# The router of twelve units: per unit with the tokens as weights, or per four units with the router's matrix as weights

## What was changed

The router of units 0 to 11 is done for four units at once. It stands at units 6, 10 and 14, behind the sums: the router's matrix, padded to 32 columns, is the weight, loaded once in each of four column groups for each half of the 256 features, and the transposed tokens of one unit move through each group. So the logits of unit c lie with the experts along partitions 32c. ScalarE copies that 128 x 128 block, TensorE transposes it, and ScalarE copies the 16 used columns of each unit out. On VectorE, `less_max` of batches 0 to 2 moves from ahead of the unit's first product to behind `skip_term`, and a wait for the logits stands ahead of `skip_term`. Units 12 to 15 keep the old router.

```diff
--- before.py
+++ after.py
@@ -55,6 +55,8 @@
 TB = GT
 BATCHES = UNITS // TB
 ROUTE0 = 6
+TOGETHER = BATCHES - 1
+EW = 2 * E
 WARM_UP = 22
 WARM_ON = 10
 DEPTH = 4
@@ -87,7 +89,7 @@
         experts = sb("experts", [P, E, W13 + W2])
         ws13 = sb("ws13", [P, LB, 2, SW])
         ws2 = sb("ws2", [P, len(CHUNKS), L])
-        wg = sb("wg", [P, LB, E])
+        wg = sb("wg", [P, LB, EW])
         toep = sb("toep", [P, H, L])
         ctx_rep = sb("ctx_rep", [P, 2, HH, L])
 
@@ -103,6 +105,7 @@
         rows = sb("rows", [P, UNITS, ROW])
         xn_tr_all = sb("xn_tr_all", [P, UNITS, LB, P])
         logits = sb("logits", [P, UNITS, E])
+        by_row = sb("by_row", [P, P])
         ln1 = sb("ln1", [P, UNITS, 8])
         ln2 = sb("ln2", [P, UNITS, 8])
         eps = sb("eps", [P, 1])
@@ -188,6 +191,8 @@
         tr_ps = bank[6][:, 0:L].rearrange("p (b n) -> p b n", b=LB)
         xn_ps = bank[7][:, 0:L].rearrange("p (b n) -> p b n", b=LB)
         logit_ps = bank[7][:, 256:256 + E]
+        by_row_ps = bank[7][:, 256:256 + P]
+        turned_ps = bank[5][:, 384:384 + P]
         map_ps = [bank[7][0:1, at:at + TILES] for at in range(0, 5 * TILES, TILES)]
         rank_ps = [bank[i][:, at:at + NE].rearrange("p (t e) -> p t e", e=E) for i, at in
                    ((5, 256), (5, 256), (6, 0), (6, NE))]
@@ -213,6 +218,7 @@
         m2, q2, e2, p2, b2 = sem("mean2"), sem("square2"), sem("vareps2"), sem("rstd2"), sem("shift2")
         row_ready, xt_done, xnt_all = sem("row_ready"), sem("xt_done"), sem("xnt_all")
         logits_done, logits_ready = sem("logits_done"), sem("logits_ready")
+        four_done, four_taken, four_turned, four_ready = sem("four_done"), sem("four_taken"), sem("four_turned"), sem("four_ready")
         r = sem("route_step")
         counted, pad_ready, owners_ready, map_done = sem("counted"), sem("pad_ready"), sem("owners_ready"), sem("map_done")
         mx_sub, exp_done, sel_ready, rank_done, slots_ready, map_ready, placed = (
@@ -240,6 +246,10 @@
 
             part = v[:, q, :]
             return bass.AP(part.tensor, part.offset + P - 1, [list(part.ap[0]), [P, LB], [-1, P]])
+
+        def singly(u):
+
+            return u - TOGETHER * TB
 
         def at_least(eng, s, n):
 
@@ -507,8 +517,19 @@
                 nc.scalar.activation(xn_tr_all[:, u, :, :], xn_ps, ACT.Copy).then_inc(xnt_all, 1)
 
             def copy_logits(u):
-                act.wait_ge(logits_done, u + 1)
+                act.wait_ge(logits_done, singly(u) + 1)
                 nc.scalar.activation(logits[:, u, :], logit_ps, ACT.Copy).then_inc(logits_ready, 1)
+
+            def copy_four(b):
+
+                act.wait_ge(four_done, b + 1)
+                if b >= 1:
+                    act.wait_ge(four_turned, b)
+                nc.scalar.activation(by_row[:], by_row_ps, ACT.Copy).then_inc(four_taken, 1)
+                act.wait_ge(four_turned, b + 1)
+                nc.scalar.activation(logits[:, b * TB:(b + 1) * TB, :],
+                                     turned_ps.rearrange("p (t e) -> p t e", e=EW)[:, :, 0:E], ACT.Copy
+                                     ).then_inc(four_ready, 1)
 
             def exponentials(b):
 
@@ -525,10 +546,12 @@
                 if u >= 2:
                     shift2(u - 2)
                     norm2(u - 2)
-                if u >= 3:
+                if singly(u - 3) >= 0:
                     copy_logits(u - 3)
                 if u + 2 < UNITS:
                     moments1(u + 2)
+                if u >= ROUTE0 and (u - ROUTE0) % TB == 0:
+                    copy_four((u - ROUTE0) // TB)
                 if u >= 2:
                     copy_xn(u - 2)
                 if u >= 1:
@@ -815,7 +838,10 @@
             def less_max(b):
                 lg = logits[:, tiles_of(b), :]
                 mx = small(0, TB)
-                dve.wait_ge(logits_ready, (b + 1) * TB)
+                if b < TOGETHER:
+                    dve.wait_ge(four_ready, b + 1)
+                else:
+                    dve.wait_ge(logits_ready, TB)
                 then(nc.vector.tensor_reduce(mx, lg, AX_X, ALU.max))
                 nc.vector.tensor_tensor(te(0), lg, mx.unsqueeze(2).to_broadcast([P, TB, E]),
                                         ALU.subtract).then_inc(mx_sub, 1)
@@ -1056,7 +1082,6 @@
                 if b >= 0 and stage == 0:
                     if b >= 1:
                         places(b - 1)
-                    less_max(b)
                 if b >= 0 and stage == 1:
                     scores(b)
                 if b >= 0 and stage == 2:
@@ -1073,7 +1098,11 @@
                     slot_of_expert(b)
                 if u + 1 < UNITS:
                     kv_blocks(u + 1)
+                if b >= 0 and stage == 0:
+                    dve.wait_ge(four_ready, b + 1)
                 skip_term(u)
+                if b >= 0 and stage == 0:
+                    less_max(b)
                 if b >= 0 and stage == 1:
                     groups(b)
                 if b >= 0 and stage == 3:
@@ -1299,19 +1328,33 @@
                 pe.wait_ge(row_ready, u + 1)
                 if u >= 1:
                     pe.wait_ge(xnt_all, u)
-                    pe.wait_ge(logits_ready, u)
+                at_least(pe, logits_ready, singly(u))
                 for blk in range(LB):
                     last = nc.tensor.transpose(xn_ps[:, blk, :], rows[:, u, blk * P:(blk + 1) * P], ident[:])
                 last.then_inc(xt_done, 1)
 
             def router(u):
-                if u == 0:
-                    pe.wait_ge(wg_in, 16)
                 pe.wait_ge(xnt_all, u + 1)
                 for blk in range(LB):
-                    last = nc.tensor.matmul(logit_ps, xn_tr_all[:, u, blk, :], wg[:, blk, :],
+                    last = nc.tensor.matmul(logit_ps, xn_tr_all[:, u, blk, :], wg[:, blk, 0:E],
                                             start=blk == 0, stop=blk == LB - 1)
                 last.then_inc(logits_done, 1)
+
+            def router_of_four(b):
+
+                if b == 0:
+                    pe.wait_ge(wg_in, 16)
+                pe.wait_ge(xnt_all, (b + 1) * TB)
+                for blk in range(LB):
+                    for c in range(TB):
+                        last = nc.tensor.matmul(by_row_ps[EW * c:EW * (c + 1)], wg[:, blk, :],
+                                                xn_tr_all[:, b * TB + c, blk, :], start=blk == 0, stop=blk == LB - 1)
+                last.then_inc(four_done, 1)
+
+            def turn_four(b):
+
+                pe.wait_ge(four_taken, b + 1)
+                nc.tensor.transpose(turned_ps, by_row[:], ident[:]).then_inc(four_turned, 1)
 
             def ranks(b):
 
@@ -1340,15 +1383,20 @@
                 if u >= 1:
                     sums(u - 1, 0)
                     sums(u - 1, 1)
+                turns = u >= ROUTE0 and (u - ROUTE0) % TB == 0
+                if turns:
+                    router_of_four((u - ROUTE0) // TB)
                 if u >= ROUTE0 and (u - ROUTE0) % TB == 3:
                     ranks((u - ROUTE0) // TB)
                 skip_sum(u)
                 if u + 1 < UNITS:
                     transpose_v(u + 1)
+                if turns:
+                    turn_four((u - ROUTE0) // TB)
                 if u >= 2:
                     transpose_xn(u - 2)
                 convolve(u, 1)
-                if u >= 2:
+                if singly(u - 2) >= 0:
                     router(u - 2)
 
             expert_of = [pe.alloc_register(f"expert_of{b}") for b in range(DEPTH)]
@@ -1406,7 +1454,7 @@
             def tile_lists():
 
                 pe.wait_ge(owners_ready, 1)
-                pe.wait_ge(logits_ready, UNITS)
+                pe.wait_ge(logits_ready, TB)
                 pe.wait_ge(xnt_all, UNITS)
                 for i in range(5):
                     last = nc.tensor.transpose(map_ps[i], tmp[0:TILES, 8 + i:9 + i], ident[0:TILES, 0:TILES])
@@ -1545,7 +1593,7 @@
         "toep_in": np.lib.stride_tricks.sliding_window_view(
             np.pad(np.asarray(L0_xattn_k), ((0, 0), (P - 1, 0))), L, axis=1).transpose(1, 0, 2),
         "bias_in": np.repeat(np.asarray(fside_S2_0).reshape(2, HH, 1, C), 2, axis=2).reshape(2, P).T,
-        "wg_in": np.asarray(L0_ffn_Wg).T.reshape(LB, P, E).transpose(1, 0, 2),
+        "wg_in": np.pad(np.asarray(L0_ffn_Wg).T.reshape(LB, P, E).transpose(1, 0, 2), ((0, 0), (0, 0), (0, EW - E))),
         "experts_in": np.concatenate([
             up_w.reshape(E, 2 * INTER, LB, P).transpose(3, 0, 2, 1).reshape(P, E, W13),
             np.pad(np.asarray(L0_ffn_W2).reshape(E, L, 2, HI).transpose(3, 0, 2, 1).reshape(HI, E, W2),
```

## The program it belongs to

```python
# B=16 batches, D=128, L=256; NH=8, H=D//NH=16
x = x + conv_attention(layernorm(x), k, bias, ctx, ctx)
#   kv = v[:, :, :, None, :] * ctx[:, :, None, :, :]
#   y  = irfft(rfft(kv) * rfft(k)) + kv * bias ;  out = einsum('bhijl,bhil->bhjl', y, ctx)
xt = layernorm(x).reshape(-1, 256)                  # T = 2048 tokens
scores = softmax(xt @ Wg.T)                         # Wg: 16 experts x 256
gidx = top_k(scores.reshape(T, 4, 4).max(-1), 2)    # the 2 best of 4 groups
topi = top_k(masked_by_group(scores), 4)            # 4 experts of each token
combine = zeros((T, 16)).at[arange(T)[:, None], topi].add(scores[topi])
h = silu(einsum('td,eid->eti', xt, W1)) * einsum('td,eid->eti', xt, W3)
y = einsum('etd,te->td', einsum('eti,edi->etd', h, W2), combine)
z = silu(xt @ Ws1.T) * (xt @ Ws3.T) @ Ws2.T          # shared expert
x = x + y + z
```

## The kernel as it stood

| what | value |
|---|---|
| median of three runs | 398.09 us (397.99 to 398.44) |
| span of the profiled execution (beside 398.09 us) | 395.4 us |
| TensorE matmuls busy | 384.7 us, 97% |
| VectorE busy | 244.1 us, 62% |
| ScalarE busy | 162.9 us, 41% |
| GpSimd busy | 180.3 us, 46% |
| TensorE share of the chain that ended last | 79% |
| VectorE share of it | 10% |

### Profiler output for the unedited kernel

One profiled execution on the slowest core, in us unless ns is written; L12 is line 12 of the kernel. 1 busy time (PEld: TensorE's weight loads), 2 busy tenths in 40 slices (PEclk: granted clock), 3 DMA queues, 4 the chain that ended last, 5 costly groups with the idle time before them and its releaser, 6 DMA issues.

```text
span 395.4 us, 9070 instructions
## 1 busy us (share of the span) xinstructions
PE 384.7 (97%) x2146; PEld 279.3 (71%) x2147; DVE 244.1 (62%) x676; ACT 162.9 (41%) x494; POOL 180.3 (46%) x225
## 2 busy tenths in 40 slices
PE   6999999999999999999999999999999999999996
PEld 6788888888888546555667675446767777777765
DVE  3577577987988465788735344443445464646466
ACT  5347656564564362101124333333333333334431
POOL 3254323337888573565553333333333333334333
PEclk9999999999999999999999999999999999999999
DMA  7974474368879996256376873334474737362737
GB/s 248 363 254 139 163 277 144 133 206 278 309 250 335 414 419 258 96 207 223 104 215 219 321 239 107 87 95 134 127 246 136 242 115 242 115 232 103 264 97 251
DMA packets 37812, 83.09 MB, mean 210 GB/s; under 512 B 5930, under 2 KB 25870, under 8 KB 35728
## 3 DMA queue, kind: packets, MB, share of 16 engines
q1 hardware_dynamic: 31248, 64.83, 49.1%
q0 software_dynamic: 6528, 17.84, 11.6%
HBM read 60.21 MB, written 23.48 MB: 212 GB/s over the span
## 4 chain that ended last, share of the span: by engine, by line
PE 79%; DVE 10%; DMA 4%; issue 2%; ACT 2%; SPq 1%; DVEq 1%; POOL 0%; POOLq 0%
PE heads L1382 18%; PE bank L1456 13%; PE heads L1271 11%; PE heads L1424 7%; PE heads L1273 5%; PE bank L1437 5%; PE heads L1392 4%; PE bank L1403 4%; PE bank L1285 3%; DVE kv L734 3%; PE heads L1374 3%; DMA toep<-toep_in 2%; PE bank L1448 2%; DVE prod L763 2%; DMA y_scratch<-toep,dest_i 2%
## 5 line engine op out<-in xcount | busy, mean ns | idle before, releaser
L716 POOL DMA_INDIRECT y_scratch<-toep,dest_i x72 | 71.8, 997 | 112.0 <-DVE dest_i L1131 96.0
L1382 PE MATMUL heads<-experts,toep 128*128 x256 | 86.6, 461 | 0.6 <-DVE toep L1089 0.5
L1271 PE MATMUL heads<-toep,kv 128*128 128x256 f32 x256 | 77.9, 386 | 1.9 <-DVE kv L734 0.8
L661 POOL DMA_INDIRECT rows_scratch<-rows,slot_i x64 | 63.3, 989 | 35.4 <-issue 19.5
L1456 PE MATMUL bank<-experts,toep 88*128 x256 | 66.2, 381 | 1.6 <-DVE toep L1096 1.6
L553 ACT ACTIVATE toep<-heads 128x176 f32<-128x176 f32 x72 | 22.8, 317 | 78.1 <-PE heads L1382 67.2
L1382 PEld LDWEIGHTS heads<-experts,toep 128*128 128x128 f32 x256 | 43.7, 190 | 14.8 <-issue 1.1
L1273 PEld LDWEIGHTS heads<-toep,kv 128*128 128x128 f32 x256 | 48.7, 190 | 6.5
L763 DVE TENSOR_TENSOR prod<-heads,ctx_rep 128x1024 f32<-128x1024 f32 x32 | 39.1, 1221 | 22.3 <-PE bank L1285 19.9
L1096 DVE COPY toep<-heads 88x256 f32<-88x256 f32 x72 | 30.2, 419 | 31.1 <-PE heads L1392 31.1
L1273 PE MATMUL heads<-toep,kv 128*128 128x128 f32 x256 | 49.2, 274 | 0.0
(11 more groups left out here) (240 smaller groups left out, 513.4 us busy)
## 6 DMA issues: line engine op xcount, KB each, us to landing
ctx_rep<-ctxr_in SPq DMA_DIRECT2D x16, 1024.0 KB, 5.0
experts<-experts_in SPq DMA_DIRECT2D x16, 608.0 KB
toep<-rows_scratch SPq DMA_DIRECT2D x56, 144.0 KB
prod<-y_scratch SPq DMA_DIRECT2D x5, 1024.0 KB, 5.5
rows_scratch<-pad_row SPq DMA_DIRECT2D x17, 144.0 KB, 1.8
ctx_tr<-ctxt_in SPq DMA_DIRECT2D x16, 128.0 KB
toep<-toep_in SPq DMA_DIRECT2D x4, 512.0 KB, 7.0
ctx_n<-ctx_in SPq DMA_DIRECT2D x16, 128.0 KB, 2.1
```

Source lines behind the costliest of these rows:

```text
L661: pool.indirect_dma_start(rows_d, bass.IndirectOffsetOnAxis(ap=slot_i[:, u, k:k + 1].bitcast(U32), axis=0), rows[:, u, :], None).then_inc( ...
L716: pool.indirect_dma_start(y_d, bass.IndirectOffsetOnAxis(ap=dest_i[b][:, 0:1].bitcast(U32), axis=0), y_sb[b], None, bounds_check=TOPK * TO ...
L1271: nc.tensor.matmul(y_ps[par][:, i, :], kv[:, q, 0, h * P:(h + 1) * P], toep[:, q * HH + h, :], start=True, stop=False)
L1382: last = nc.tensor.matmul(up_ps[p], x_tr[p][:, blk, :], up_w(e, blk), start=blk == 0, stop=blk == LB - 1)
```

## Measured

The edit hardly moved the run time (-0.42%).

The kernel after took 396.34 us (median of 20 runs) beside 397.47 us for the kernel before in 20 runs; the ratio is 0.9958, with a 95% interval of 0.9945 to 0.9971. Timed again on another chip it was 395.74 us beside 397.39 us, 0.9955 (0.9940 to 0.9970). So it is faster by some 0.4%: 1.2 to 2.2 us by the first interval, while the two medians lie 1.1 us apart.

What follows compares the result with a forecast made beforehand. TensorE, almost never idle in units 0 to 15, was taken as the bound unless VectorE sets the pace. Routers gain 3.4 us, groups cost 2.1 us: 1.3 us less, 396.7 us, between 395.2 and 398.2 us.

Steps and rivals of the forecast that it cites:

- three terms of the sum: Attention units: twelve routers removed, 5.0 us; four of them bring nothing, leaving 3.4 us; three groups added, 2.1 us.
- That TensorE sets the pace and the gain reaches the end: Units 0 to 15: TensorE almost never idle; later stages start earlier and keep it busy, so 1.3 us reaches the end.
- What a router costs: TensorE, units 0 to 11: four matmuls of 16 columns per router, taken as 0.42 us a unit, 5.0 us in all.
- the wait of the very first router: First router on TensorE: its wait was to bring a little beyond the 1.3 us, with no size given.
- That the second and third units of a batch together save nothing: Two such pairs: savings return as longer TensorE waits for VectorE's kv, so four of twelve routers bring nothing.
- That nothing else is taken back, 1.7 us in all: Units 0 to 11: only four of twelve routers are lost to kv waits; 8 x 0.42 = 3.4 us remain.
- What is added: TensorE, three times: sixteen matmuls at 0.55 us plus one transpose at 0.15 us, 0.7 us each, 2.1 us in all.
- The way to the other side: Column groups run serially, 1.8 us a batch, plus 0.4 us copy wait: three times 2.3 us, 401.6 us; slower overall 0.08.

## Looking back

### Why the prediction was right where it was, and where it missed

The main cause of the measured outcome: twelve routers of one unit, 0.44 us of TensorE each, were replaced by three groups of four that cost 0.55 us each with their transpose, on the engine that sets the pace of the units. That alone would bring 3.6 us (12 x 0.44 - 3 x 0.55), and waits took 2.7 us of it back, some 2.5 us for VectorE's product kv and 0.2 us for normed rows. The stretch of the units, from the sums of the first to the sums of the fifteenth, shrank by 0.90 us (109.67 to 108.77 us; 1.10 us in a second pair of traces). With VectorE's kv halved in both kernels, which leaves out part of the attention, the same change shrank it by 3.1 us; the half microsecond short of 3.6 us was a new wait in unit 13, for normed rows from ScalarE.

The forecast was 396.7 us, from 398.09 us, 0.35% faster; measured were 396.34 us and 0.42% (0.29 to 0.55%). Direction and reason held, but three terms of the sum were mis-sized: too little was taken back (by 1.0 us), the routers were worth 0.2 us more and the groups cost 0.45 us less. That these nearly cancel, to 0.9 us of stretch beside a forecast of 1.3 us, is luck. So is part of the match in microseconds, since the kernel before itself took 397.47 us over 20 runs and not the 398.09 us of the first three.

- That TensorE sets the pace and the gain reaches the end: held. Behind the units both kernels need the same time, 267.45 and 267.36 us.
- What a router costs, taken as 0.42 us: plain units took 7.75 us with it and 7.31 us without it once kv was halved, 0.44 us. The little more that the wait of the very first router was to bring did not show: unit 2 took 7.76 us before, like its neighbours.
- That the second and third units of a batch together save nothing: held. Units 7 and 8 took 16.15 us together before and 16.18 us after, units 11 and 12 took 15.99 and 16.00 us; the waits of 0.47 and 0.31 us for kv in units 8 and 12 became 1.18 and 0.91 us.
- That nothing else is taken back, 1.7 us in all: mis-sized, it was 2.7 us. In the plain units 2 to 5 (units with nothing of the routing on TensorE but the router itself) waits for kv took back 0.12 us each (7.43 us beside 7.31 us), in unit 9 0.3 us (7.69 beside 7.40 us). In unit 13 another 0.2 us was lost, but not to kv, which was there 0.22 us ahead of its use: the transposes of the normed rows began 0.39 us behind those of v, where 0.22 us is usual (in the second pair of traces they did not). Of 5.3 us of routers 2.5 us remained, not 3.4 us.
- Why the plain units wait was there to be read in the trace of the kernel before: kv ended 0.40 us ahead of its use, less than the 0.44 us of the router that was taken away. After the change it ended 0.06 us ahead. VectorE wasn't busy until then: it idled 2.2 us in the kernel after and 2.5 us in the kernel before, in each such unit, until TensorE's sums released the product ahead of kv.
- What is added, forecast as 0.7 us a group: mis-sized, 0.55 us. With the sixteen matmuls done twice, each unit with a group took 0.44 us more, and the transpose takes 0.11 us. The sums, with twice the moving columns, took 0.89 us up to the start of the group, so half the columns cost half the time, and the loads of 32 columns did not hold the groups up, as I had feared. In units 6 and 10 a further 0.12 us is hidden, since the group stands where a plain unit would have waited for kv (7.85 us beside 7.43 us).
- The way to the other side, column groups one after another and a wait for ScalarE's copy: neither came. The group of sixteen with 128 moving columns took 0.44 us, a quarter of what sixteen full-width matmuls of 128 columns take at 0.11 us each (the transposes, two in 0.22 us). The copy, 0.28 us, was over before the transpose's turn came. By the Trainium skill, page "TensorE: Matmul & The Clock Gate", section "Why this matters for your kernels", matmuls whose outputs start at different multiples of 32 partitions lie in different column groups and run concurrently; the trace agrees, with these 0.44 us. The Trainium skill, page "TensorEngine Tiling (Array Packing)", section "When to Use Tiling", names the swap of the stationary and the streaming side with fourfold column tiling for a right side of 32 columns; here that side has 16, padded to 32, and the swap took 0.55 us of TensorE, transpose included, in place of 4 x 0.44 us.
- That VectorE's own new order (the subtraction of the largest logit moved behind the skip term) brings nothing was taken for granted. Alone in the kernel before it measured 0.9974 in one comparison and 0.9990 (0.9974 to 1.0006) in the next, with the stretch at 109.66 and 109.91 us, so not below that of before (109.67 and 109.75 us) by more than 0.01 us; an unchanged copy of before measured 1.0003. On one chip the whole change took 395.74 us, the order alone 397.28 us.

What stays open: the timed gain is some 1.7 us by the ratio, 1.1 to 1.7 us by the medians, and the stretch explains 0.9 to 1.1 us of it; the rest shows in no pair of profiles, and the lower end of the interval, 1.2 us, leaves almost nothing of it. Also open: on the first two chips that ran the experiments, kernels measured 0.5 to 1.8 us further below the kernel before than their traced stretches say (with half kv 2.5 us beside 1.1 us, with the choice moved 0.8 beside 0.3 us, with the new order alone 1.1 us beside nothing, with the group done twice 0.9 us below although its stretch is 0.85 us longer). No copy of the kernel before was timed there; on the third chip, where one was, it and the new order alone came out within 0.1 us of before. So the account above rests on the stretches in the traces, and times against before from those two chips aren't evidence for a microsecond.

### What to carry to other kernels

Before taking work off the busiest engine, look for the result it awaits next, and measure in the trace how long ahead of its use that result is ready: here it was 0.40 us in a plain unit, so taking off 0.44 us brought 0.32 us, and in units 8 and 12, where it was not ready in time even before, it brought less than nothing. Ask as well what lets the awaited work begin: kv began 2.28 us behind TensorE's own sums in both kernels, so the lost part can only come back if that chain gets shorter (not tried here). Work of a second engine that stands ahead of the awaited result and is itself not urgent (here 1.2 us of choosing) is worth moving: it gave the kernel after another 1.0 us of stretch. It comes back in part where its own result is awaited (0.5 us in unit 9). A narrow product with many tokens was cheaper here with the narrow matrix as the weight, in four column groups, and one transpose for all: 0.55 us for four units in place of 1.76 us.

### What the runs showed of the hardware that was not expected

A small VectorE instruction of 64 columns (its two inputs lie in SBUF) took 0.23 us in the kernel after and 0.77 us in unit 12 of the kernel with the group done twice, where GpSimd had begun a multiplication 0.04 us earlier; the choice, the product and kv behind it were all late by that, and the wait for kv in unit 12 was 1.52 us in place of 0.91 us. VectorE's timeline of that run:

```profile
104.22 0.22 DVE L878 TENSOR_TENSOR route_tmp<-route_tmp 128x64 f32<-128x64 f32 x1
104.48 0.77 DVE L879 SCALAR_TENSOR_TENSOR route_tmp<-route_tmp 128x64 f32<-128x64 f32 x1
105.28 0.41 DVE L883 MAX8 top<-route_tmp 128x8 f32<-128x16 f32 x4
```

and GpSimd's in the same run:

```profile
104.44 0.73 POOL L668 TENSOR_TENSOR vc<-v,ctx_n 128x256 f32<-128x256 f32 x1 [0.35 <-DMA ctx_n<-ctx_in]
```

Both end within 0.1 us of each other (105.25 and 105.17 us). The kernel before has the same pair, with another VectorE instruction of this kind that takes 0.22 us in the kernel after:

```profile
119.87 0.78 DVE L884 SCALAR_TENSOR_TENSOR rows<-route_tmp,io_tok 128x64 f32<-128x64 f32 x1
...
119.84 0.73 POOL L645 TENSOR_TENSOR vc<-v,ctx_n 128x256 f32<-128x256 f32 x1
```

With the choice moved behind kv in the kernel before, VectorE began this instruction at 87.86 us, 0.01 us ahead of GpSimd's multiplication, and took 0.22 us; with the new order alone it began just as closely ahead (120.23 and 120.24 us) and took 0.82 us, so at such a distance the printed starts don't tell which engine was first. The Trainium skill, page "SBUF — State Buffer", section "SBUF: two separate sides", says of the port pair shared by VectorE and GpSimd that it is "an exclusive lock, not a bandwidth split", and that the one that comes later is fully blocked; the pairs that begin 0.03 us or more apart agree with it. GpSimd's small instructions of one column did not hold VectorE up: in the kernel after one ran from 71.23 us for 0.55 us, and VectorE's instruction at 71.60 us took 0.23 us. Which of the two engines begins first shifts with everything else, so part of the difference between two executions of one kernel may be of this kind; that was not measured.
